# Short attention's probabilities turned through DRAM and VectorE in 23 of 64 quarters

### What is the reference?

```python
# x (16, 512, 256); 16 heads of 16; out is what attention adds to x
q = heads(x @ Wq); k_s, v_s = split(x @ Wkv_short); k_l, v_l = split(x @ Wkv_long)
short = softmax(q @ k_s.T / 4 - abs(i - j) * (1 - decay)) @ v_s
long = softmax(q @ k_l.T / 4) @ v_l
x = layernorm(x + (sigmoid(mix) * short + (1 - sigmoid(mix)) * long) @ Wo)
# gated recurrence over the 16 sequences, state c (512 rows, 256)
for t in range(16):
    f, i, g = sigmoid(x[t] @ wf.T + c @ uf.T + bf), sigmoid(x[t] @ wi.T + c @ ui.T + bi), tanh(x[t] @ wc.T + c @ uc.T + bc)
    c = f * c + i * g
out = layernorm(x + tanh(x @ wo.T + c @ uo.T + bo))
```

### What does the change do?

The 23 short-attention quarters 5, 7, ... 49 (`MOVED`) are no longer transposed by TensorE. ScalarE writes their exponentials into a buffer `apart`, and GpSimd normalises them there. For each pair of units, four transfers write the 32-row blocks to DRAM and one reads them back, so that each group of 32 partitions holds its own keys' columns; that is ten transfers and 2 MB moved in each such quarter. VectorE turns 32x32 blocks into `turned_moved`, and TensorE weighs such a quarter three quarters after its scores instead of one. In the other quarters some of the copies of transposed units go from VectorE to ScalarE: VectorE had 128 copies and has 36, ScalarE has 128 before and after. The outputs of long and short attention lie in separate regions of `out_ps` and are summed by VectorE after each half of the heads, in four operations. The value tiles become a ring of nine, the queries come in five parts, the key ring is two, and the output projection and recurrence of a group start three quarters later.

```diff
+
+MOVED = range(5, 50, 2)
...
     first[0] = [("k", 1), ("v", (0, 0)), ("v", (0, 1))]
     second[0] = [("v", (0, 2)), ("v", (0, 3))]
...
+        for c in range(TC):
+
+            n = 4 * b - (2 if b > 1 else 3) + c
+            if n % 4 == 1 and n >= 5:
+                first[n].insert(0, ("v", (b, c)))
+            elif outputs_late(n):
+                first[n].append(("v", (b, c)))
+            else:
+                second[n].append(("v", (b, c)))
...
+BY_PE = [n for n in range(QUARTERS) if n not in MOVED]
+PE_TURNED = {4 * n + j: 4 * i + j for i, n in enumerate(BY_PE) for j in range(4)}
+WEIGHED_IN = {n: n + (3 if n in MOVED else 1) for n in range(QUARTERS)}
...
+        vals = sb("vals", [P, V_RING, 2, H])
+        turned, turned_moved = sb("turned", [P, T_RING, TC, P]), sb("turned_moved", [P, 4, TC, P])
...
+        apart, blocks0 = sb("apart", [P, 2, 4, 2, TC, 32]), sb("blocks0", [P, 2, 4, 2, TC, 32])
+        blocks = [blocks0[:, :, :, :, :, :], raw[:, 0:2048].rearrange("p (v a u c j) -> p v a u c j", v=2, a=4, u=2, c=TC)]
+
+        passing = nc.dram_tensor("passing", (2, 2, 4, 32, 4, 256), F32, kind="Internal").ap()
...
+        def slot_free(eng, u):
+
+            was = u - P_RING
+            if was in PE_TURNED:
+                eng.wait_ge(turn_full, PE_TURNED[was] + 1)
+            elif was >= 0:
+                eng.wait_ge(exp_done, was + 1)
...
+            def move(n):
+                i = MOVED.index(n)
+                for v in range(2):
+                    sp.wait_ge(normed, 4 * n + 2 * v + 2)
+                    for a in range(4):
+                        src = apart[32 * a:32 * a + 32, v, :, :, :, :].rearrange("p r u c j -> p r (u c j)")
+                        sp.dma_start(passing[i % 2, v, :, :, a, :].rearrange("r p n -> p r n"), src).then_inc(apart_out[v], 16)
+                for v in range(2):
+                    sp.wait_ge(apart_out[v], 64 * (i + 1))
+                    if i >= 2 and v == 0:
+                        sp.wait_ge(block_turned, 4 * (i - 1))
+                    sp.dma_start(blocks[i % 2][:, v, :, :, :, :].rearrange("p a u c j -> p (a u c j)"),
+                                 passing[i % 2, v].rearrange("r p a n -> (r p) (a n)")).then_inc(blocks_in[v], 16)
...
+            for n in MOVED:
+                if n > 5 and n % 4 == 1:
+                    load_x(n // 4 + 2)
+                if n in (13, 29):
+                    load_queries(3 if n == 13 else 4)
+                move(n)
...
+                at = apart[:, u % 4 // 2, :, u % 2, :, :].rearrange("p r c j -> p r (c j)") if n in MOVED else probs[:, u % P_RING, :]
+                pool.tensor_scalar(at, at, inverse[:, u % 8:u % 8 + 1], share, ALU.mult, ALU.mult).then_inc(normed, 1)
...
+                if not short:
+                    slot_free(act, u)
                 src = probs[:, u % P_RING, :] if short else scores_ps[u % 4][:, :]
-                act.activation(probs[:, u % P_RING, :], src, ACT.Exp, bias=least[:, u % 8:u % 8 + 1], scale=-1.0,
+                dst = probs[:, u % P_RING, :]
+                if n in MOVED:
+                    src = src.rearrange("p (c r j) -> p c r j", c=TC, r=4)
+                    dst = apart[:, u % 4 // 2, :, u % 2, :, :].rearrange("p r c j -> p c r j")
+                    if n != MOVED[0] and u % 2 == 0:
+                        act.wait_ge(apart_out[u % 4 // 2], 64 * MOVED.index(n))
...
-                if 1 <= n <= QUARTERS:
+                if n in MOVED:
+
+                    for j in range(2):
+                        exponent(4 * n + j)
+                        turn_out(4 * n - 2 + j)
+                elif n - 1 in BY_PE:
                     turn_out(4 * n - 2)
-                if n < QUARTERS:
+                    if turned_by_act(4 * n - 1):
+                        turn_out(4 * n - 1)
+                if n < QUARTERS and n not in MOVED:
                     exponent(4 * n)
...
@@ -497,7 +594,7 @@
                 if kind == "v":
...
+                b, half, at = n // 4, half_of(n), TAKEN_AT[n]
+                dve.wait_ge(weighed, WEIGHED_AT[n] + 1)
+                if b and half == 0:
                     dve.wait_ge(ot_done, b)
-                dve.tensor_scalar(own[:, :, :], out_ps[:, b % 2, :, 0, :], mask[:, 0:1], None, ALU.mult).then_inc(out_step, 1)
-                dve.wait_ge(out_step, b + 1)
-                dve.scalar_tensor_tensor(ot[:, :, :], out_ps[:, b % 2, :, 1, :], mask[:, 1:2], own[:, :, :], ALU.mult, ALU.add).then_inc(out_taken, 1)
+                if at:
+                    dve.wait_ge(out_taken, at)
+                dve.tensor_copy(both[:, :, :], out_ps[:, half, 0, :, :]).then_inc(out_step, 1)
+                dve.wait_ge(out_step, 3 * at + 1)
+                dve.tensor_tensor(both[:, :, :], out_ps[:, half, 1, :, :], both[:, :, :], ALU.add).then_inc(out_step, 1)
+                dve.wait_ge(out_step, 3 * at + 2)
+                dve.tensor_scalar(own[:, :], both[:, 0, :], mask[:, 0:1], None, ALU.mult).then_inc(out_step, 1)
+                dve.wait_ge(out_step, 3 * at + 3)
+                dve.scalar_tensor_tensor(ot[:, half, :], both[:, 1, :], mask[:, 1:2], own[:, :], ALU.mult, ALU.add).then_inc(out_taken, 1)
+
+            def turn_blocks(n, j):
+
+                i = MOVED.index(n)
+                if j % 2 == 0:
+                    dve.wait_ge(blocks_in[j // 2], 16 * (i + 1))
+                if i:
+                    dve.wait_ge(weighed, WEIGHED_AT[MOVED[i - 1]] + 1)
+                src = blocks[i % 2][:, j // 2, :, j % 2, :, :].rearrange("p a c j -> p c a j")
+                dve.transpose(turned_moved[:, j, :, :].rearrange("p c (a i) -> p c a i", a=4), src).then_inc(block_turned, 1)
...
+                if n - 3 in MOVED:
+                    turn_blocks(n - 3, 1)
+                    turn_blocks(n - 3, 2)
                 if n < QUARTERS:
                     find_least(4 * n)
                     find_least(4 * n + 1)
-                if 1 <= n <= QUARTERS:
+                if n - 3 in MOVED:
+                    turn_blocks(n - 3, 3)
+
+                taken_first = outputs_late(n - 1)
+                if taken_first:
+                    for done in HALVES:
+                        if n == TAKEN_IN[done]:
+                            take_outputs(done)
+                if n - 1 in BY_PE and not turned_by_act(4 * n - 1):
                     turn_out(4 * n - 1)
                 if n < QUARTERS:
                     invert(4 * n)
...
+                if n < QUARTERS:
+                    find_least(4 * n + 3)
                 for task in FIRST[n]:
                     take(task)
                 if n < QUARTERS:
-                    find_least(4 * n + 3)
                     invert(4 * n + 2)
-                    turn_out(4 * n + 1)
+                    if n - 2 in MOVED:
+                        turn_blocks(n - 2, 0)
+                    if n in BY_PE and not turned_by_act(4 * n + 1):
+                        turn_out(4 * n + 1)
                     invert(4 * n + 3)
...
+                if n in MOVED:
+                    pe.wait_ge(block_turned, 4 * MOVED.index(n) + 4)
+                else:
+                    for j in range(PAIRS):
+                        emptied_after(pe, ("turn", 4 * n + j))
...
+                if b and att == 0:
+
+                    pe.wait_ge(out_taken, TAKEN_AT[n - 3] + 1)
...
-                        last = pe.matmul(out_ps[rows, b % 2, half, :, :].rearrange("p h q -> p (h q)"), vals[b % 2][:, c, att, cols],
-                                         turned[:, (4 * n + j) % T_RING, c, :], start=(att == 0 and c == 0), stop=(att == 1 and c == TC - 1))
+                        last = pe.matmul(out_ps[rows, half, att, :, :].rearrange("p h q -> p (h q)"), vals[:, (TC * b + c) % V_RING, att, cols],
+                                         turned_of(n, j)[:, c, :], start=c == 0, stop=c == TC - 1)
...
+                if n - 1 in BY_PE:
                     turn(4 * n - 2)
                     turn(4 * n - 1)
                 for task in FIRST[n]:
                     work_on(task)
-                if 1 <= n <= QUARTERS:
-                    weigh(n - 1)
-                if n < QUARTERS:
+                if not outputs_late(n):
+                    for done in WEIGHED:
+                        if n == WEIGHED_IN[done]:
+                            weigh(done)
+                if n in BY_PE:
                     turn(4 * n)
                     turn(4 * n + 1)
-                for task in SECOND[n]:
+                if outputs_late(n):
+                    for task in SECOND[n]:
+                        work_on(task)
+                    for done in WEIGHED:
+                        if n == WEIGHED_IN[done]:
+                            weigh(done)
+                for task in SECOND[n] if not outputs_late(n) else ():
```

More of the change, by code:

```diff
@@ L26 @@
 BIG = 3.0e38
-Q_PARTS = [(0, 2), (2, 9), (9, 16)]
+Q_PARTS = [(0, 2), (2, 4), (4, 8), (8, 12), (12, 16)]
+Q_RING = 8
+PART_IN = {4: 1, 10: 2, 26: 3, 42: 4}
 WARM_UPS = 16
```

(97 more changed lines are left out.)

38 lines of the change are left out of this document (15 added, 23 removed).

### What does the profiler show before the change?

How to read it: one execution, slowest core, us unless ns; L and a number is a source line. 1 busy time by engine, 2 the same in 40 slices (tenths; PEclk the granted TensorE clock), 3 DMA queues, 4 the chain that set the end, 5 groups by cost and what they waited for, 6 DMA issues and landing times.

```text
span 579.0 us, 13106 instructions; the slowest of 8 cores (576.5 to 579.0 us)
## 1 busy us (share of the span) xinstructions
PE 541.5 (94%) x4820; PEld 384.4 (66%) x4820; DVE 446.8 (77%) x1126; ACT 329.9 (57%) x806; POOL 299.4 (52%) x423
## 2 busy tenths in 40 slices
PE   8999989999999999999999999999999999998760
PEld 7666656677667776767767766767767666765540
DVE  2886878788887868778787878778787878788745
ACT  3666656566554746655566556665566555655424
POOL 0665564755555454645655454745565455534204
PEclk9999989999999999999999999999999999999965
DMA  6910420010101001010101001010101000000002
GB/s 147 263 60 1 107 72 2 1 38 1 38 1 39 1 2 38 1 38 2 37 1 38 2 3 36 2 37 1 38 1 37 2 1 2 2 1 2 1 0 72
DMA packets 11148, 16.95 MB, mean 29 GB/s; under 512 B 1296, under 2 KB 5968, under 8 KB 11088
## 3 DMA queue, kind: packets, MB, share of 16 engines
q1 hardware_dynamic: 10544, 15.73, 9.7%
q10 hardware_dynamic: 544, 0.39, 0.3%
HBM read 15.08 MB, written 1.05 MB: 28 GB/s over the span
## 4 chain that ended last, share of the span: by engine, by line
PE 79%; DVE 10%; ACT 5%; issue 3%; DMA 1%; POOL 1%; SPq 0%; ACTq 0%; POOLq 0%; DVEq 0%
PE work L722 31%; PE work L830 20%; PE out_ps L847 10%; PE scores_ps L821 10%; ACT probs L411 3%; PE scores_ps L854 2%; PE work L732 2%; DMA x_in<-in_xT 1%; DVE least L597 1%; PE work L730 1%; PE work L736 1%; DVE probs L594 1%; DVE turned L605 1%; PE scores_ps L722 1%; DVE vals L500 1%
## 5 line engine op out<-in xcount | busy, mean ns | idle before, releaser
L299 POOL TENSOR_SCALAR probs<-probs,inverse,small 128x512 f32<-128x512 f32 x256 | 202.3, 795 | 213.6 <-DVE inverse L601 212.9
L416 ACT ACTIVATE turned<-work 128x512 f32<-128x512 f32 x128 | 76.5, 597 | 186.0 <-PE work L830 185.5
L830 PEld LDWEIGHTS work<-ident_sb,probs 128*128 128x128 f32 x1024 | 108.6, 141 | 72.9 <-issue 69.9
L830 PE MATMUL work<-ident_sb,probs 128*128 128x128 f32 x1024 | 146.6, 281 | 3.8 <-POOL probs L299 2.8
L605 DVE COPY turned<-work 128x512 f32<-128x512 f32 x128 | 87.5, 684 | 29.4 <-PE work L830 29.4
L411 ACT ACTIVATE probs<-probs,least 128x512 f32<-128x512 f32 x128 | 91.2, 714 | 2.7 <-DVE least L594 2.3
L411 ACT ACTIVATE probs<-scores_ps,least 128x512 f32<-128x512 f32 x128 | 87.0, 684 | 6.3 <-DVE least L597 6.3
L594 DVE CUSTOM_DVE_ANT_0 probs<-scores_ps,dist_sb 128x512 f32<-128x512 f32 x128 | 85.3, 685 | 6.4 <-PE scores_ps L821 5.8
L597 DVE TENSOR_REDUCE least<-scores_ps 128x1 f32<-128x512 f32 x128 | 83.8, 676 | 3.6 <-PE scores_ps L821 2.8
L847 PE MATMUL out_ps<-turned,vals 128*32 128x128 f32 x2048 | 69.2, 275 | 7.4 <-DVE turned L605 4.1
L821 PE MATMUL scores_ps<-keys,q_pairs 32*128 32x512 f32 x512 | 73.8, 646 | 0.7 <-ACT keys L392 0.7
(11 more groups left out here) (150 smaller groups left out, 701.2 us busy)
## 6 DMA issues: line engine op xcount, KB each, us to landing
x_in<-in_xT SPq DMA_DIRECT2D x16, 512.0 KB, 3.6
xq_in<-in_xq SPq DMA_DIRECT2D x2, 448.0 KB, 10.3
x<-in_x_own SPq DMA_DIRECT2D x1, 896.0 KB, 6.1
out<-xo SPq DMA_DIRECT2D x7, 128.0 KB, 1.7
x<-in_uc SPq DMA_DIRECT2D x1, 768.0 KB, 9.8
xo<-in_wx SPq DMA_DIRECT2D x1, 768.0 KB, 14.7
raw<-in_wk SPq DMA_DIRECT2D x2, 256.0 KB, 6.3
raw<-in_wv SPq DMA_DIRECT2D x1, 512.0 KB, 4.5
```

The costliest lines, as they stand in the source:

```text
L299: pool.tensor_scalar(probs[:, u % P_RING, :], probs[:, u % P_RING, :], inverse[:, u % 8:u % 8 + 1], share, ALU.mult, ALU.mult).then_inc(no ...
L416: act.activation(turned[:, u % T_RING, :, :].rearrange("p c n -> p (c n)"), bank_of(("turn", u)), ACT.Copy).then_inc(emptied[BANKS["turn", ...
L830: last = pe.transpose(dst[:, P * c:P * c + P], probs[:, u % P_RING, P * c:P * c + P], ident_sb[:, :])
```

### How fast was the old version?

| | |
|---|---|
| time, median of 3 runs | 581.36 us (580.57 to 582.0) |
| profiled execution | 580.82 us, span 579.0 us |
| TensorE busy | 541.5 us, 94% |
| VectorE busy | 446.8 us, 77% |
| ScalarE busy | 329.9 us, 57% |
| GpSimd busy | 299.4 us, 52% |
| mean granted clock of TensorE, by core | 0.975 to 0.982 |
| bytes moved by DMA | 16.95 MB, 29 GB/s |
| TensorE's share of the chain that ended last | 79% |

### What did the forecast say?

TensorE, full from 177 to 311 us, was taken to bound the kernel by its order of work. 23 moved quarters keeping 1.5 us each gain 35 us, less 2 us for crowded last quarters: 549 us, between 536 and 566.

### Faster or slower?

The edit cost 8.2% of the run time.

| | before | after |
|---|---|---|
| time, median | 581.14 us (4 runs) | 628.94 us (4 runs) |
| ratio, 95% interval | 1 | 1.082 (1.080 to 1.084) |
| profiled execution, span | 580.82, 579.0 us | 628.75, 626.9 us |
| TensorE busy | 541.5 us, 94% | 525.6 us, 84% |
| VectorE busy | 446.8 us, 77% | 460.4 us, 73% |

The change is 8% slower. (In some runs of these kernels the cores of a die show a lower clock and a time 1.5 to 8% longer; ratios leave them out, and where such runs would shift a median the text gives the others.)

A forecast was written before the change was run, and what follows sets the result against it.

The forecast's parts named there:

- The transposes that TensorE saves: In 23 of 64 quarters TensorE no longer transposes the probabilities: 2.3 us per quarter, 52.7 us off the path.
- What VectorE does more: VectorE's 92 block turns cost the same as the copies given up, 684 ns; output sums 1.3 us more per four quarters.
- The transfers: 2 MB per moved quarter, through about 10 us after the last normalisation, inside the two quarters (over 14 us) scheduled.
- a pair of quarters, one of them moved, at about 15.2 us: TensorE 14.45 us and VectorE 14 us, waiting for each other: 1.5 of 2.3 us saved stay, 35 us over 23.
- The end: Later outputs crowd the last quarters: 2 us taken off the gain.
- The rival named for a slower kernel: Late blocks hold VectorE at the block turn: 2 us lost in each of 23 pairs, about 592 us; slower 0.10.

### Why was the prediction wrong?

The forecast was 549 us (536 to 566) and faster with a chance of 0.87; the kernel took 628.94 us against 581.14.

- **The transposes that TensorE saves: nearly right.** The forecast took 52.7 us off TensorE for 23 quarters. Its transposes fell from 146.6 to 97.1 us, by 49.5, and in quarters without a long wait it shows: quarter 27 took 8.4 us before and 6.35 us after.
- **What VectorE does more: right.** A block turn was priced as a copy, 684 ns, and takes 693; the sums were put at 1.3 us more for each sequence and are about 1.5 (four operations of 0.26 to 0.29 us for each half of the heads, instead of two of 0.35 for both).
- **The transfers: right but for the first.** They were said to be through about 10 us after the last normalisation, within two quarters. In quarters 25 and 27 the last block landed 7.5 and 10.6 us after it. In quarter 7 ScalarE waited 7.72 us for the first blocks to leave its buffer. Leaving all transfers out gave about 5 us of 48, in quarters 6 to 11.
- **The step that failed: a pair of quarters, one of them moved, at about 15.2 us.** It was built on 14.45 us for TensorE (the pair's length before, less the transposes) and 14 us of work for VectorE (it has 13.4), with 0.75 us for waiting on each other. Measured over 16 quarters it is 143.64 / 8 = 18.0 us. Neither engine is full: TensorE is busy for 87% of that stretch and VectorE for 75%. So 3.5 us came on top of the 14.45, where 0.75 were allowed: 2.1 us of them are more idle time of TensorE (19.4 us instead of 2.3 over eight pairs), and 1.4 us are more busy time. If all 23 pairs cost what these eight do (an estimate), this step is some 63 of the 80 us between forecast and measurement. The allowance was not read from the order of work, though VectorE's list could have been laid beside TensorE's: with the rest of the recurrence and two block turns ahead of it, quarter 28's first minimum starts 3.2 us after the scores start, and the first normalised unit releases TensorE at 6.2 us, while TensorE, with transposes taken out, has 4.1 us of other work.
- **A step that was missing: the clock.** The forecast took TensorE at full speed because the stretch showed 1.00. Behind most places where TensorE had waited, 2 to 3 us at once or 1.2 and 0.8 us in a row, the granted clock fell to 0.5, 2.4 to 1.2 GHz; behind the wait in quarter 28 the next 32 products took 1.92 us instead of 1.08. Over the stretch it averages 0.93, some 20 us at the lower clock, which can account for up to 1.3 us of each pair. Over the whole run TensorE's busy time fell by 15.9 us only; from the mean clocks of the two profiled cores (0.93 over 626.9 us, 0.975 over 579.0) the lower clock took about 29 us of full speed, an estimate. With products of a constant put into these waits the clock stays at 1.00 in that stretch and the kernel takes 611.34 us, 17.6 less. By the Trainium skill, "TensorE: Matmul & The Clock Gate", Part 1, hardware passes half of the pulses of a 2.4 GHz clock or all of them, by how busy the array has been; these traces agree, with products of the same shape at 1.92 and 1.08 us.
- **The end: mis-sized.** 2 us were taken off for the crowded last quarters. Quarters 51 to 62 take 116.4 us against 101.1: 15.3 us. None of them is moved, and a kernel with no moved quarter at all but the same later values, projection and recurrence takes 112.4 us there, so about 11 of the 15 us are the shifted order of work. TensorE waits 1.4 and 2.8 us for values computed a quarter later, and 1.6 us for the first norm; projection and recurrence also stand closer together there.
- **The rival named for a slower kernel: wrong in its mechanism.** It was late blocks at which VectorE would stand. VectorE doesn't idle ahead of any of its 92 block turns, and without any transfer the kernel still takes about 624 us.

The main cause, shown: the change frees TensorE but not the chain of scores, minimum, exponential, normalising and transpose, and its order of work puts longer pieces of VectorE into that chain and into the waits at the norm and the recurrence. TensorE then idles 19.4 us of 143.64 (2.3 of 133.11 before), and its clock falls behind that. Each was changed by itself with the same moved quarters: three of the four block turns put behind the minima gave 14 us (614.70), the norm scaled earlier 12 us (617.28), a clock held by filling products 18 us (611.34). All of them, with the last values a quarter earlier, brought the kernel from 629 to between 586 and 588 us, and the middle stretch of 16 quarters to 127.0 us, below the 133.1 of before. So the moved quarters can pay, 5 to 6 us in that stretch, once these waits are gone; the whole kernel still takes 1.0% more than before. Leaving the block turns out altogether gave 27.6 us; so the turns, with all that hangs on them, are some 58% of the loss, and their place is about half of that.

A kernel with no quarter moved and nearly all the rest of the edit kept took 626.43 us. That looks as if the rest cost everything, but most of it is one wait of its own: with the value tiles back in their old quarter it takes 593.38 us. 12 us of the rest of the edit stay there without a known cause; in the 16 middle quarters that kernel takes 133.1 us, as before, so they lie outside, 5.8 of them in quarters 51 to 62. How much of these the change itself pays was not measured.

### What carries over to other kernels?

Work taken off a full engine pays only as far as the chain through the other engines is shorter than what that engine has left to do meanwhile: lay the fixed orders of two engines side by side for one period and follow the first and last unit through them, before adding up busy times. Once the engine waits, price the clock too: in this kernel waits of 2 to 3 us in TensorE often cost it again behind the wait, though not each time. And an experiment that leaves one part of an edit out may bring out a wait that the whole edit hid; look at its own trace before its time is charged to the rest.

### What did the runs show of the hardware?

- VectorE turns 128x512 f32 in 32x32 blocks in 693 ns, from a source whose free dimensions are reordered by the access, about what a copy of that size from TensorE's banks takes (684 ns). The Trainium skill, "VectorE: DVE Perf Modes", "The three transpose paths", has VectorE turning within 32x32 blocks only, which is why the blocks are moved through DRAM here.
- Eight cores moving 2 MB each in every second quarter (135 GB/s per core, DMA busy for half of the time) delayed little: the load of x of 512 KB landed in 6.7 us instead of 3.6, and taking all these transfers out gave about 5 us, most of it from one wait of 7.72 us behind the first of them.
- The granted clock fell behind waits of TensorE of 2.04 us, and of 1.21 and 0.81 us in a row, and stayed at 1.00 behind the one of 2.81 us in quarter 29.
- Work that nobody needs can make a kernel faster: 51 more matmuls in the 16 quarters (1,120 against 1,069), 8.2 us less.
